# Scores and row maxima from two-part float32r q and k, two heads in the row halves of the array

## The chip, the cores and the metric

The kernel runs on one core of one Trainium2 chip. The metric is the device time of one launch, in microseconds (us); less is better.

## The reference, cut to what matters

```python
# x: (4, 1024, 256) f32; 16 heads of 16 dimensions; feed-forward width 1024
xn = _layernorm(x)
qkv = xn @ w_attn + b_attn                      # q, k, v: (4, 16, 1024, 16)
q, k = _apply_rope(q, cos, sin), _apply_rope(k, cos, sin)
scores = einsum('bhtd,bhsd->bhts', q, k)
scores = where(causal, scores, -inf)
attn = softmax(scores, axis=-1) * E ** (-0.5)
o = einsum('bhts,bhsd->bhtd', attn, v)
s = o.transpose(0, 2, 1, 3).reshape(B, T, E) @ w_proj + b_proj
g = silu( (silu(xn @ Wg.T) * (xn @ Wu.T)) @ Wd.T )   # Wg, Wu, Wd from int32, zero point and scale
out = x + s * g
```

## The kernel before

For each of 4 batches the kernel works through 4 groups of 4 heads, 16 groups in all. A group has 12 steps, one for each pair of a half of the query tokens (512) and a block of 128 keys; blocks on the diagonal are narrower (512, 384, 256, 128 query tokens). At each of the 48 positions (step, head) TensorE makes one tile of transposed scores of this group (`ks` against `qs`, with two extra rows that subtract the row maximum), ScalarE takes its exponential into `prob`, TensorE makes one tile of plain scores of the next group for its row maxima (`pe_mx`), VectorE reduces that tile (`dve_mx`), and TensorE runs one or more matmuls of the feed-forward part (`pe_gated`). At the end of each step TensorE multiplies the previous step's `prob` with the values (`pe_pv`). After the 12 steps comes a tail: the projection of q and k of the group three ahead (`pe_p`), the transposition of the maxima (`pe_ct`) and the down projection (`pe_down`). q and k are split into three bf16 parts and scores are summed over six products of parts in one contraction of 96 rows (98 with the shift); each engine runs in program order, and semaphores tie them.

Of the kernel before, what the change touches and what calls it, by code (L numbers as in the profile page):

```python
# [18 lines left out]
GH = 4  # L19
# [8 lines left out]
MX_TILES = [(c, i, h) for c, tiles in ((0, (2, 3, 1, 0, 4, 5, 6, 7)), (1, (7, 6, 5, 4))) for i in tiles for h in range(GH)]  # L28
# [3 lines left out]
LT_STEPS = (8, 10)  # L32
# [3 lines left out]
TERMS = 6  # L36
KROWS = TERMS * D
PARTS = 3
CPARTS = 2
UNITS = 4  # L40
# [17 lines left out]
BANK_ST, BANK_MX, BANK_PV, BANK_G, BANK_U, BANK_X = 0, 2, 4, 5, 6, 7  # L58
# [15 lines left out]
assert NMX == NPOS  # L74
# [31 lines left out]
def build(nc, x, w_attn, b_attn, w_proj, b_proj, gate_w, gate_scale, up_w, up_scale, down_w, down_scale,  # L106
# [3 lines left out]
    with ctx:  # L110
# [10 lines left out]
        causal = sb("causal", [P, CH], BF16)  # L121
# [20 lines left out]
        qf = sb("qf", [P, NC, CH])  # L142
        qks = sb("qks", [P, PARTS, T], BF16)
        qs = [sb(f"qs{i}", [KROWS + CPARTS, GH, T], BF16) for i in range(2)]
        ks = [sb(f"ks{i}", [KROWS + CPARTS, GH, T], BF16) for i in range(2)]
# [6 lines left out]
        mx = sb("mx", [P, GH, NJ])  # L152
        cs = sb("cs", [P, CPARTS, GH * NJ], BF16)
        ct = sb("ct", [CPARTS * GH * NJ, P], BF16)
# [29 lines left out]
        bank = [ctx.enter_context(nc.psum_tensor(f"bank{i}", [P, CH], F32)) for i in range(8)]  # L184
        scratch = nc.dram_tensor("qk_parts", (2, P, PARTS, T), BF16, kind="Internal").ap()
# [16 lines left out]
        ones_done = sem("ones_done")  # L202
        wd_scaled = sem("wd_scaled")
# [15 lines left out]
        p_read = sem("p_read")  # L219
        hi_done = sem("hi_done")  # L220
        rest_done = sem("rest_done")
        mid_done = sem("mid_done")
# [5 lines left out]
        v_read = sem("v_read")  # L228
        mx_done = sem("mx_done")
# [35 lines left out]
        EXP0, MXR0, PV0, O0, PAIR0 = 2, 2, PR, 1, NC  # L265
# [9 lines left out]
        def store_parts(sp, g, par):  # L275
            sp.wait_ge(split_done, count(NC * (g + 1)))
            sp.dma_start(scratch[par], qks[:, :, :]).then_inc(qks_out, 16)
            sp.wait_ge(qks_out, count(16 * (g + 1)))

        def load_half(sp, par, side, c, done):  # L280


            dst = (qs, ks)[side][par]
            parts = scratch[par, side * GH * D:(side + 1) * GH * D].rearrange("(h d) a t -> a d h t", h=GH)
            for row, part in enumerate(((0, 0, 0, 1, 1, 2), (0, 1, 2, 0, 1, 0))[side]):
                sp.dma_start(dst[row * D:(row + 1) * D, :, c * CH:(c + 1) * CH],
                             parts[part, :, :, c * CH:(c + 1) * CH]).then_inc(done[par], 16)

        def load_shift(sp, g, par):

            sp.wait_ge(ct_read, count(g + 1))
            for a in range(CPARTS):
                sp.dma_start(qs[par][KROWS + a:KROWS + a + 1, :, :].rearrange("o h (i c) -> o (h i) c", c=P),
                             ct[a * GH * NJ:(a + 1) * GH * NJ, :]).then_inc(ct_in, 16)
# [39 lines left out]
        def _(sp):  # L334
# [19 lines left out]
            sp.dma_start(di, down_w.rearrange("(n p) h -> p n h", p=P)).then_inc(down_in, 16)  # L354
            for g in range(2):
# [12 lines left out]
        def pool_rest(pool, g, c):  # L368
            pool.wait_ge(hi_done, count(NC * g + c + 1))
            nc.gpsimd.tensor_tensor(qf[:, c, :], qf[:, c, :], qks[:, 0, c * CH:(c + 1) * CH], ALU.subtract).then_inc(rest_done, 1)  # L370

# [3 lines left out]

        def pool_low(pool, g, c):
            pool.wait_ge(mid_done, count(NC * g + c + 1))
            nc.gpsimd.tensor_tensor(qks[:, 2, c * CH:(c + 1) * CH], qf[:, c, :], qks[:, 1, c * CH:(c + 1) * CH],
                                    ALU.subtract).then_inc(split_done, 1)
# [23 lines left out]
        def pool_batch(pool, b, last):  # L403
            for s in range(SLOTS):
                g = SLOTS * b + s
                for k in range(NSTEP):
# [7 lines left out]
                    if not (last and s >= SLOTS - 2):  # L414
                        if k < NC:
                            pool_rest(pool, g + 2, k)
                        if 4 <= k < 4 + NC:
                            pool_low(pool, g + 2, k - 4)
                    if s == 1 and not last and 4 <= k < 8:
                        for t in range(2 * k - 8, 2 * k - 6):  # L420
                            pool_row(pool, b + 1, t)
# [15 lines left out]
        def _(pool):  # L437
# [6 lines left out]
            nc.gpsimd.affine_select(out=causal[:, CH - P:CH], in_=causal[:, CH - P:CH], compare_op=ALU.is_ge, fill=LOWEST,  # L444
# [16 lines left out]
            for par in range(2):  # L461
                pool.wait_ge(pool_step, 4 + par)
                nc.gpsimd.memset(ks[par][KROWS:KROWS + CPARTS, :, :], 1.0).then_inc(pool_step, 1)
            pool.wait_ge(pool_step, 6)
            pool.wait_ge(rope_done, 2)
            nc.gpsimd.memset(vals_all[:, :], float(E) ** 0.5).then_inc(ones_done, 1)
# [3 lines left out]
            for g in range(2):  # L470
                for c in range(NC):
                    pool_rest(pool, g, c)
# [16 lines left out]
        def act_p(act, g, s, n, c):  # L489

            act.wait_ge(p_done, count(NC * g + n + 1))
            act.wait_ge(split_done, count(NC * g))
            nc.scalar.activation(qf[:, c, :], bank[BANK_G + c][:, :], ACT.Identity, bias=bqk[:, s:s + 1]).then_inc(p_read, 1)  # L493

        def act_high(act, g, c):
            act.wait_ge(p_read, count(NC * (g + 1)))
            if c == 0:
                act.wait_ge(qks_out, count(16 * g))
            nc.scalar.activation(qks[:, 0, c * CH:(c + 1) * CH], qf[:, c, :], ACT.Copy).then_inc(hi_done, 1)

        def act_mid(act, g, c):
            act.wait_ge(rest_done, count(NC * g + c + 1))
            nc.scalar.activation(qks[:, 1, c * CH:(c + 1) * CH], qf[:, c, :], ACT.Copy).then_inc(mid_done, 1)
# [8 lines left out]
        def act_ct(act, g):  # L512
            act.wait_ge(ct_done, count(g + 1))
            act.wait_ge(ct_in, count(16 * CPARTS * g))
            nc.scalar.activation(ct[:, :], bank[BANK_X][:, :].bitcast(BF16)[0:CPARTS * GH * NJ, 0:P], ACT.Copy).then_inc(ct_read, 1)
# [18 lines left out]
        def act_batch(act, b, last):  # L534
            for s in range(SLOTS):
                g = SLOTS * b + s
                for k in range(NSTEP):
                    _, n = step_tokens(k)
                    for h in range(GH):
# [4 lines left out]
                        nc.scalar.activation(prob[:, k % PR, h, 0:n], bank[BANK_ST + i % 2][:, 0:n], ACT.Exp).then_inc(exp_done, 1)  # L544
# [11 lines left out]
                        if not (last and s >= SLOTS - 2):  # L556
                            if k == 0 and h % 2:
                                act_high(act, g + 2, h // 2)
                            if k in (2, 3) and h == 3:
                                act_mid(act, g + 2, k - 2)  # L560
# [8 lines left out]
                        if s == 1 and not last and k - 1 in LT_STEPS and h == 1:  # L569
                            if k - 1 == LT_STEPS[0]:  # L570
# [4 lines left out]
                            act_lt(act, b + 1, LT_STEPS.index(k - 1), BANK_X)  # L575
                more = not (last and s >= SLOTS - 3)
                act_hid(act, g, UNITS - 1)
                if s == 1 and not last:
# [4 lines left out]
                order = CHUNKS_AT[s]  # L583
                if more:
                    act_p(act, g + 3, (s + 3) % SLOTS, 0, order[0])
                if not (last and s == SLOTS - 1):
                    act_ct(act, g + 1)
                if more:
                    act_p(act, g + 3, (s + 3) % SLOTS, 1, order[1])
# [7 lines left out]
        def _(act):  # L597
# [7 lines left out]
            for c in range(NC):  # L605
                act_p(act, 0, 0, c, c)
# [9 lines left out]
            for g in range(1, 3):  # L616
                for c in range(NC):
                    act_p(act, g, g, c, c)
# [15 lines left out]
        def pe_p(pe, s, c):  # L634

            for k in range(KT):
                for n, (x_part, w_part) in enumerate(SPLIT_TERMS):
                    mm = nc.tensor.matmul(bank[BANK_G + c][:, :], wqk[:, w_part, k, s, :], xnT[:, x_part, k, c * CH:(c + 1) * CH],  # L638
# [12 lines left out]
        def mx_bank(m, first):  # L651

            return bank[m % 4] if first else bank[BANK_MX + m % 2]

        def pe_mx(pe, g, m, par, first=False):

            c, i, h = MX_TILES[m]
            n = min((i + 1) * P - c * CH, CH)
            if not first:
                pe.wait_ge(mx_read, count(NMX * g + m + 1))  # L660
            elif m >= 4:
                pe.wait_ge(mx_read, MXR0 + m - 4 + 1)
            nc.tensor.matmul(mx_bank(m, first)[:, 0:n], qs[par][0:KROWS, h, i * P:(i + 1) * P],  # L663
                             ks[par][0:KROWS, h, c * CH:c * CH + n], start=True, stop=True).then_inc(mx_done, 1)

        def pe_ct(pe, g):
            pe.wait_ge(cs_done, count(g + 1))
            pe.sem_inc(held_pe, 1)
            nc.tensor.transpose(bank[BANK_X][:, :].bitcast(BF16)[0:CPARTS * GH * NJ, 0:P],
                                cs[:, :, :].rearrange("p a n -> p (a n)"), identb[:, :]).then_inc(ct_done, 1)  # L670
# [33 lines left out]
        def pe_gated(pe, b, s, unit, f):  # L704
# [484 lines left out]
```

## Time and profile before

| | us |
|---|---|
| time, median of 3 runs (lowest, highest) | 975.27 (974.75, 975.87) |
| span of the profiled execution, whose own time isn't listed apart from these runs | 973.1 |
| TensorE matmul busy (PE) | 883.9 (91%) |
| VectorE busy (DVE) | 701.9 (72%) |
| ScalarE busy (ACT) | 508.1 (52%) |
| GpSimd busy (POOL) | 326.6 (34%) |
| chain of work that ended last | PE 71%, DVE 15%, issue 9% |

Busy time is the time in which an engine had an instruction running; matmuls overlap in the pipeline, so the mean duration of one is longer than the time from one to the next. L746 is the matmul of the transposed scores, L663 that of the scores for the maxima, L721 the feed-forward matmuls, L687 prob times values, L699 the down projection, L638 the projection of q and k. L965 is VectorE's masked maximum (with a second instruction that reads the result back), L968 its plain maximum.

### The profile page before, as it was taken

The page shows a single profiled execution, that of the slowest core. Times are in us where ns is not written, and L with a number is a line of the kernel's source. Part 1 is how long each engine was busy: PE and PEld are TensorE (multiplying, and loading weights), DVE is VectorE, ACT ScalarE, POOL GpSimd, SP SyncE. Part 2 cuts the span into 40 slices and gives each one's busy share as a digit, 9 for nine tenths or more (in the row PEclk, how much of TensorE's full clock was granted, in tenths as well). Part 3 has the DMA queues.
Part 4 walks back from the last instruction along what each step waited for, and adds up shares of the span by engine and source line. Part 5 has one row for each costly group of instructions (what it writes and reads, how often), then busy time and mean ns, then how long its engine had stood idle before and what let it go on. Part 6 is the DMA issues. An engine that isn't in the chain of part 4 may idle for free.

```text
span 973.1 us, 19596 instructions
## 1 busy us (share of the span) xinstructions
PE 883.9 (91%) x5256; PEld 474.3 (49%) x5256; DVE 701.9 (72%) x1859; ACT 508.1 (52%) x1063; POOL 326.6 (34%) x351
## 2 busy tenths in 40 slices
PE   0677999999999899989999899999999999999996
PEld 0551445453638435453646535463545646453535
DVE  7878777858686786868586786858586886868424
ACT  0320666656462564747473374647475384746470
POOL 6230324523231522723332322714242323322233
PEclk9995899999999899999999899999999999999998
DMA  7241211121111211121111211211111111120001
GB/s 211 79 133 28 80 31 34 66 77 66 35 66 36 89 66 34 66 78 66 34 62 39 90 66 35 66 59 69 43 57 37 58 66 34 66 77 1 2 1 44
DMA packets 53427, 57.11 MB, mean 59 GB/s; under 512 B 10689, under 2 KB 50497, under 8 KB 53314
## 3 DMA queue, kind: packets, MB, share of 16 engines
q1 hardware_dynamic: 53314, 55.75, 17.9%
q8 instruction: 53, 0.87, 0.4%
q14 instruction: 60, 0.49, 0.2%
HBM read 38.68 MB, written 16.78 MB: 57 GB/s over the span
## 4 chain that ended last, share of the span: by engine, by line
PE 71%; DVE 15%; issue 9%; POOL 1%; DVEq 1%; ACT 1%; DMA 1%; POOLq 0%; SPq 0%; ACTq 0%
PE bank L721 15%; PE bank L687 13%; PE bank L663 12%; PE bank L746 12%; PE bank L699 9%; PE bank L638 5%; DVE mx L968 3%; PE bank L819 2%; DVE mx L965 2%; DVE bank L965 2%; DVE o_rows L986 1%; PE bank L647 1%; PE bank L631 1%; DVE stats L889 1%; DMA xin<-in_L_attn_x 1%
## 5 line engine op out<-in xcount | busy, mean ns | idle before, releaser
L544 ACT ACTIVATE prob<-bank 128x512 f32<-128x512 f32 (+3 forms) x768 | 362.4, 491 | 302.4 <-PE bank L746 290.7
L663 PE MATMUL bank<-ks,qs 96*128 96x512 bf16 (+3 forms) x768 | 261.0, 342 | 23.6 <-DVE mx L965 15.1
L746 PE MATMUL bank<-qs,ks 98*128 98x512 bf16 (+3 forms) x768 | 262.0, 341 | 3.6 <-DMA qs<-ct 3.2
L412 POOL TENSOR_SCALAR_AFFINE_SELECT prob<-prob 128x512 f32<-128x512 f32 x128 | 81.3, 635 | 458.1 <-ACT prob L544 458.1
L746 PEld LDWEIGHTS bank<-qs,ks 98*128 98x128 bf16 x768 | 75.0, 98 | 239.1 <-ACT prob L544 128.1
L968 DVE TENSOR_REDUCE mx<-bank 128x1 f32<-128x512 f32 x256 | 167.3, 683 | 28.8 <-PE bank L663 28.7
L687 PE MATMUL bank<-prob,vals 128*32 128x512 f32 (+3 forms) x1536 | 163.6, 498 | 0.6 <-POOL prob L412 0.6
L965 DVE CUSTOM_DVE_ANT_0 bank<-bank,causal,mx 128x512 f32<-128x512 f32 (+3 forms) x256 | 137.9, 556 | 32.6 <-PE bank L663 24.8
L965 DVE CUSTOM_DVE_ANT_0 bank<-bank,causal 128x384 f32<-128x384 f32 (+3 forms) x256 | 124.7, 504 | 34.6 <-PE bank L663 25.7
L663 PEld LDWEIGHTS bank<-ks,qs 96*128 96x128 bf16 x768 | 75.7, 99 | 76.0 <-DVE mx L965 49.1
L374 POOL TENSOR_TENSOR hid<-gated,hid 128x512 fp32r<-128x512 f32 x64 | 82.8, 1294 | 85.3 <-ACT hid L510 85.2
L721 PE MATMUL bank<-xnT,wu 128*128 128x512 f32 x192 | 104.5, 547 | 0.0
L721 PE MATMUL bank<-xnT,wg 128*128 128x512 f32 x192 | 103.3, 553 | 1.2 <-DVE th L1066 1.0
L699 PE MATMUL bank<-wd,hid 128*128 128x256 f32 x768 | 98.2, 288 | 5.3 <-ACT qf L493 2.8
L721 PE MATMUL bank<-xnF,wu 128*128 128x512 f32 x192 | 101.3, 538 | 0.0
L699 PEld LDWEIGHTS bank<-wd,hid 128*128 128x128 f32 x768 | 96.8, 194 | 8.2 <-issue 7.3
L721 PE MATMUL bank<-xnF,wg 128*128 128x512 f32 x192 | 98.0, 530 | 0.0
L965 DVE DVE_READ_ACCUMULATOR2_ANT mx<- 128x1 f32 x512 | 72.7, 142 | 0.0
L1051 DVE TENSOR_TENSOR gacc<-bank,gacc 128x512 f32<-128x512 f32 x16 | 11.1, 692 | 63.5 <-PE bank L699 63.5
L638 PE MATMUL bank<-xnT,wqk 128*128 128x512 f32 x192 | 55.5, 429 | 0.5 <-DVE xnT L926 0.5
L687 PEld LDWEIGHTS bank<-prob,vals 128*32 128x32 f32 x1536 | 30.2, 108 | 52.7 <-issue 38.1
L1016 DVE SCALAR_TENSOR_TENSOR gated<-th,bank 128x512 f32<-128x512 f32 x64 | 43.6, 680 | 17.1 <-ACT th L555 9.0
(103 smaller groups left out, 922.7 us busy)
## 6 DMA issues: line engine op xcount, KB each, us to landing
qk_parts<-qks SPq DMA_DIRECT2D x16, 768.0 KB, 3.3
qs<-qk_parts SPq DMA_DIRECT2D x192, 64.0 KB, 2.3
ks<-qk_parts SPq DMA_DIRECT2D x192, 64.0 KB, 2.3
xin<-in_L_attn_x SPq DMA_DIRECT2D x8, 1024.0 KB, 5.5
out_y<-xin SPq DMA_DIRECT2D x16, 256.0 KB, 2.2
prob<-in_L_ffn_gate_w SPq DMA_DIRECT2D x1, 1024.0 KB, 7.1
prob<-in_L_ffn_up_w SPq DMA_DIRECT2D x1, 1024.0 KB, 9.4
gacc<-in_L_ffn_down_w SPq DMA_DIRECT2D x1, 1024.0 KB, 4.8
```

The source lines that it names most:

```text
L374: nc.gpsimd.tensor_tensor(hid[:, 1, unit, :], gated[:, :], hid[:, 0, unit, :].bitcast(F32), ALU.subtract).then_inc(hid_low_done, 1)
L412: nc.gpsimd.affine_select(out=own, in_=own, compare_op=ALU.is_ge, fill=0.0, base=0, pattern=[[0, GH], [1, P]], channel_multiplier=-1).then ...
L544: nc.scalar.activation(prob[:, k % PR, h, 0:n], bank[BANK_ST + i % 2][:, 0:n], ACT.Exp).then_inc(exp_done, 1)
L638: mm = nc.tensor.matmul(bank[BANK_G + c][:, :], wqk[:, w_part, k, s, :], xnT[:, x_part, k, c * CH:(c + 1) * CH], start=(k == 0 and n == 0) ...
L663: nc.tensor.matmul(mx_bank(m, first)[:, 0:n], qs[par][0:KROWS, h, i * P:(i + 1) * P], ks[par][0:KROWS, h, c * CH:c * CH + n], start=True, ...
L687: mm = nc.tensor.matmul(bank[BANK_PV][32 * h:32 * h + 32, at:at + n], vals_all[:, v_at:v_at + BLK], prob[:, k % PR, h, 0:n], start=(j == 0 ...
L699: mm = nc.tensor.matmul(bank[BANK_G + m][:, i * E:(i + 1) * E], hid[:, h_part, unit, tokens], wd[:, w_part, UNITS * (s % 2) + unit, :], st ...
L721: mm = nc.tensor.matmul(dst[:, :], w[:, w_part, kt, t * P:(t + 1) * P], rows, start=(f % half == 0), stop=(f % half == half - 1))
L746: nc.tensor.matmul(bank[BANK_ST + i % 2][:, 0:n], ks[par][:, h, j * P:(j + 1) * P], qs[par][:, h, first:first + n], start=True, stop=True) ...
L965: nc.vector.tensor_tensor_reduce(src, src, causal[:, CH - n:CH], 1.0, dst if c else LOWEST, ALU.add, ALU.max, dst).then_inc(mx_read, 1)
L968: nc.vector.tensor_reduce(dst, src, AX.X, ALU.max).then_inc(mx_read, 1)
L1016: nc.vector.scalar_tensor_tensor(out=gated[:, :], in0=th[:, :], scalar=1.0, in1=bank[BANK_G][:, :], op0=ALU.add, op1=ALU.mult).then_inc(g_ ...
```

## The change

q and k are kept as two float32r parts (high and low) instead of three bf16 parts, and a score is the sum of three products of parts: 48 rows of contraction, 50 with the shift. Two heads stand in one tile of 128 partitions, one from row 0, one from row 64, and their matmuls go to two banks, in pairs. The causal mask of a diagonal block is added by TensorE (identity times a 128x128 mask, accumulated in the bank); VectorE takes the maxima of both heads with one instruction over two banks. Transposed scores have three banks instead of two; the scores for the maxima have two banks, which one pair fills. The projections of the tail go to these two banks instead of the feed-forward's. ScalarE writes the high part straight from the projection and VectorE the low part; the passes of ScalarE and GpSimd over the bf16 parts are gone. The core of the diff:

```diff
+HP = GH // 2
+ROWG = P // 2
-TERMS = 6
+TERMS = 3
-PARTS = 3
+PARTS = 2
-BANK_ST, BANK_MX, BANK_PV, BANK_G, BANK_U, BANK_X = 0, 2, 4, 5, 6, 7
+NST = 3
+BANK_ST, BANK_MX, BANK_X, BANK_PV, BANK_G, BANK_U = 0, 3, 4, 5, 6, 7
+P_BANKS = (BANK_MX, BANK_MX + 1)
...
-        qs = [sb(f"qs{i}", [KROWS + CPARTS, GH, T], BF16) for i in range(2)]
-        ks = [sb(f"ks{i}", [KROWS + CPARTS, GH, T], BF16) for i in range(2)]
+        qs = [sb(f"qs{i}", [P, HP, T], F32R) for i in range(2)]
+        ks = [sb(f"ks{i}", [P, HP, T], F32R) for i in range(2)]
...
-        def mx_bank(m, first):
-
-            return bank[m % 4] if first else bank[BANK_MX + m % 2]
+        def mx_banks(m, first):
+
+            return st[:, 0:2, :] if first and m % 2 else mb[:, :, :]
 
         def pe_mx(pe, g, m, par, first=False):
 
-            c, i, h = MX_TILES[m]
+            c, i, pair = MX_TILES[m]
             n = min((i + 1) * P - c * CH, CH)
+            diag = (i + 1) * P <= (c + 1) * CH
+            dst = mx_banks(m, first)
             if not first:
-                pe.wait_ge(mx_read, count(NMX * g + m + 1))
-            elif m >= 4:
-                pe.wait_ge(mx_read, MXR0 + m - 4 + 1)
-            nc.tensor.matmul(mx_bank(m, first)[:, 0:n], qs[par][0:KROWS, h, i * P:(i + 1) * P],
-                             ks[par][0:KROWS, h, c * CH:c * CH + n], start=True, stop=True).then_inc(mx_done, 1)
+                pe.wait_ge(mx_read, count(NMX * g + m))
+            elif m >= 2:
+                pe.wait_ge(mx_read, m - 1)
+            for r in range(2):
+                at = r * ROWG
+                mm = nc.tensor.matmul(dst[:, r, 0:n], qs[par][at:at + KROWS, pair, i * P:(i + 1) * P],
+                                      ks[par][at:at + KROWS, pair, c * CH:c * CH + n], start=True, stop=not diag,
+                                      skip_group_check=True)
+            if diag:
+
+                for r in range(2):
+                    mm = nc.tensor.matmul(dst[:, r, n - P:n], identb[:, :], causal[:, :], start=False, stop=True,
+                                          skip_group_check=True)
+            mm.then_inc(mx_done, 1)
...
-                    for h in range(GH):
-                        i = GH * k + h
-
-                        pe.wait_ge(exp_done, count(NPOS * g + i + 1))
-                        nc.tensor.matmul(bank[BANK_ST + i % 2][:, 0:n], ks[par][:, h, j * P:(j + 1) * P],
-                                         qs[par][:, h, first:first + n], start=True, stop=True).then_inc(st_done, 1)
-                        if not (last and s == SLOTS - 1):
-                            pe_mx(pe, g + 1, i, 1 - par)
-                        for n_f in GATED_AT[i]:
-                            pe_gated(pe, b, s, n_f // GATED, n_f % GATED)
+                    for pair in range(HP):
+                        p = HP * k + pair
+
+                        pe.wait_ge(exp_done, count(NPOS * g + 2 * p + 1))
+                        for r in range(2):
+                            at = r * ROWG
+                            nc.tensor.matmul(bank[BANK_ST + (2 * p + r) % NST][:, 0:n], ks[par][at:at + KDIM, pair, j * P:(j + 1) * P],
+                                             qs[par][at:at + KDIM, pair, first:first + n], start=True, stop=True).then_inc(st_done, 1)
+                        if not (last and s == SLOTS - 1):
...
+                            pe_mx(pe, g + 1, p, 1 - par)
+                        for n_f in GATED_AT[2 * p] + GATED_AT[2 * p + 1]:
+                            pe_gated(pe, b, s, n_f // GATED, n_f % GATED, last)
                     if k:
                         pe_pv(pe, b, s, k - 1)
...
+                if more:
+                    pe.wait_ge(mx_read, count(NMX * (g + 2)))
+                    pe_p(pe, (s + 3) % SLOTS, order[0], P_BANKS[0])
...
+        def dve_low(dve, g, s, n, c, p_bank):
+            dve.wait_ge(hi_done, count(NC * g + n + 1))
+            nc.vector.scalar_tensor_tensor(out=qks[:, 1, c * CH:(c + 1) * CH], in0=bank[p_bank][:, :], scalar=bqk[:, s:s + 1],
+                                           in1=qks[:, 0, c * CH:(c + 1) * CH].bitcast(F32), op0=ALU.add,
+                                           op1=ALU.subtract).then_inc(split_done, 1)
...
         def dve_mx(dve, g, m, first=False):
-            c, i, h = MX_TILES[m]
+            c, i, pair = MX_TILES[m]
             n = min((i + 1) * P - c * CH, CH)
-            src = mx_bank(m, first)[:, 0:n]
-            dst = mx[:, h, i:i + 1]
             dve.wait_ge(mx_done, count(NMX * g + m + 1))
-            if i * P < (c + 1) * CH:
-
-                if c:
-                    dve.wait_ge(mx_read, count(MXR0 + NMX * g + MX_TILES.index((0, i, h)) + 1))
-                dve.sem_inc(held_dve, 1)
-                nc.vector.tensor_tensor_reduce(src, src, causal[:, CH - n:CH], 1.0, dst if c else LOWEST,
-                                               ALU.add, ALU.max, dst).then_inc(mx_read, 1)
-            else:
-                nc.vector.tensor_reduce(dst, src, AX.X, ALU.max).then_inc(mx_read, 1)
+            nc.vector.tensor_reduce(mx[:, c, :, pair, i], mx_banks(m, first)[:, :, 0:n], AX.X, ALU.max).then_inc(mx_read, 1)
```

## Rows read from the trace of the kernel before

**Rows 1.** Chain of work, one full step: start us, duration us, engine, tile, line.

```profile
278.55 0.99 PE bank L687 x8
...
282.37 0.99 PE bank L687 x8
```

**Rows 2.** Instructions in time: start us, duration us, engine, line, tiles; idle before, releaser.

```profile
268.84 0.38 PE L663 MATMUL bank<-ks,qs 96*128 96x512 bf16 x1
...
269.25 2.73 DVE L968 TENSOR_REDUCE mx<-bank 128x1 f32<-128x512 f32 x4 [0.89 <-PE bank L663]
...
275.82 2.54 DVE L968 TENSOR_REDUCE mx<-bank 128x1 f32<-128x512 f32 x4
...
276.56 0.10 PEld L663 LDWEIGHTS bank<-ks,qs 96*128 96x128 bf16 x1 [0.19 <-DVE mx L968]
```

**Rows 3.** Costliest groups, VectorE's masked maximum: count, busy us, mean ns, idle before.

```profile
L965 DVE CUSTOM_DVE_ANT_0 bank<-bank,causal,mx 128x512 f32<-128x512 f32 (+3 forms) x256 | 137.9, 556 | 32.6 <-PE bank L663 24.8
...
L965 DVE CUSTOM_DVE_ANT_0 bank<-bank,causal 128x384 f32<-128x384 f32 (+3 forms) x256 | 124.7, 504 | 34.6 <-PE bank L663 25.7
```

More of the change, by code:

```diff
@@ L26 @@
 NPOS = NSTEP * GH
-MX_TILES = [(c, i, h) for c, tiles in ((0, (2, 3, 1, 0, 4, 5, 6, 7)), (1, (7, 6, 5, 4))) for i in tiles for h in range(GH)]
+HP = GH // 2
+ROWG = P // 2
+MX_TILES = [(c, i, pair) for c, tiles in ((0, (2, 3, 1, 0, 4, 5, 6, 7)), (1, (7, 6, 5, 4))) for i in tiles for pair in range(HP)]
 NMX = len(MX_TILES)
@@ L71, in step_tokens @@
     return first, (c + 1) * CH - first
-assert NMX == NPOS
+assert 2 * NMX == NPOS and NPOS % NST == 0
 class Turn:
@@ L183, in build @@
         z = (gated, th)
-        bank = [ctx.enter_context(nc.psum_tensor(f"bank{i}", [P, CH], F32)) for i in range(8)]
-        scratch = nc.dram_tensor("qk_parts", (2, P, PARTS, T), BF16, kind="Internal").ap()
+        st = ctx.enter_context(nc.psum_tensor("st", [P, NST, CH], F32))
+        mb = ctx.enter_context(nc.psum_tensor("mb", [P, 2, CH], F32))
+        bank = [st[:, i, :] for i in range(NST)] + [mb[:, i, :] for i in range(2)]
+        bank += [ctx.enter_context(nc.psum_tensor(f"bank{i}", [P, CH], F32)) for i in range(NST + 2, 8)]
+        scratch = nc.dram_tensor("qk_parts", (2, P, PARTS, T), F32, kind="Internal").ap()
         w_in = sem("w_in")
@@ L283, in load_half @@
             dst = (qs, ks)[side][par]
[L284 to L287, printed above, removed]
+            parts = scratch[par, side * GH * D:(side + 1) * GH * D].rearrange("(p m d) a t -> a m d p t", p=HP, m=2)
+            for m in range(2):
+                for row, part in enumerate(((0, 1, 0), (0, 0, 1))[side]):
+                    at = m * ROWG + row * D
+                    sp.dma_start(dst[at:at + D, :, c * CH:(c + 1) * CH].bitcast(F32),
+                                 parts[part, m, :, :, c * CH:(c + 1) * CH]).then_inc(done[par], 16)
         def load_shift(sp, g, par):
@@ L292, in load_shift @@
             for a in range(CPARTS):
-                sp.dma_start(qs[par][KROWS + a:KROWS + a + 1, :, :].rearrange("o h (i c) -> o (h i) c", c=P),
-                             ct[a * GH * NJ:(a + 1) * GH * NJ, :]).then_inc(ct_in, 16)
+                for m in range(2):
+                    at, n = m * ROWG + KROWS + a, HP * NJ
+                    sp.dma_start(qs[par][at:at + 1, :, :].bitcast(F32).rearrange("o p (i c) -> o (p i) c", c=P),
+                                 ct[(2 * a + m) * n:(2 * a + m + 1) * n, :]).then_inc(ct_in, 16)
         def sp_batch(sp, b, last):
@@ L413, in pool_batch @@
                                                 pattern=[[0, GH], [1, P]], channel_multiplier=-1).then_inc(mask_done, 1)
[L414 to L420, printed above, removed]
+                    if s == 1 and not last and 1 <= k < 5:
+                        for t in range(2 * k - 2, 2 * k):
                             pool_row(pool, b + 1, t)
@@ L461, in _ @@
             for par in range(2):
-                pool.wait_ge(pool_step, 4 + par)
-                nc.gpsimd.memset(ks[par][KROWS:KROWS + CPARTS, :, :], 1.0).then_inc(pool_step, 1)
-            pool.wait_ge(pool_step, 6)
+                for m in range(2):
+                    at = m * ROWG + 2 * D
+                    nc.gpsimd.memset(ks[par][at:at + 2 * D, :, :].bitcast(F32), 1.0).then_inc(k_ones, 1)
             pool.wait_ge(rope_done, 2)
+            pool.wait_ge(k_ones, 4)
             nc.gpsimd.memset(vals_all[:, :], float(E) ** 0.5).then_inc(ones_done, 1)
@@ L543, in act_batch @@
                             act.wait_ge(pv_done, count(NSTEP * g + k + 1))
-                        nc.scalar.activation(prob[:, k % PR, h, 0:n], bank[BANK_ST + i % 2][:, 0:n], ACT.Exp).then_inc(exp_done, 1)
+                        nc.scalar.activation(prob[:, k % PR, h, 0:n], bank[BANK_ST + i % NST][:, 0:n], ACT.Exp).then_inc(exp_done, 1)
                         if k % 3 == 1 and h == 1:
@@ L555, in act_batch @@
                             nc.scalar.activation(th[:, :], bank[BANK_G][:, :], ACT.Tanh, scale=gsh[:, t:t + 1]).then_inc(th_done, 1)
[L556 to L560, printed above, removed]
                         if h == 3 and s == 0 and k in KEEP_STEPS:
@@ L568, in act_batch @@
                             act_tanh(act, b, 0, k // 3, th[:, :])
-                        if s == 1 and not last and k - 1 in LT_STEPS and h == 1:
-                            if k - 1 == LT_STEPS[0]:
+                        if s == 1 and not last and k in LT_STEPS and h == 1:
+                            if k == LT_STEPS[0]:
                                 act.wait_ge(p_done, count(NC * SLOTS * (b + 1)))
@@ L702, in pe_down, with pe_gated @@
             mm.then_inc(dn_done, 1)
-        def pe_gated(pe, b, s, unit, f):
+        def pe_gated(pe, b, s, unit, f, last):
             g = SLOTS * b + s
@@ L713, in pe_gated @@
                     pe.wait_ge(g_read if f == 0 else h_done, count(UNITS * g + unit + FREE))
+                    if f and s == 1 and not last and 3 * unit in LT_STEPS:
+                        pe.wait_ge(lt_read, count(4 * (b + 1) + LT_STEPS.index(3 * unit) + 1))
                 elif s:
@@ L757, in pe_batch @@
                             pe.wait_ge(xn_done, count(NJ * (b + 2)))
-                            pe.wait_ge(ct_read, count(g + 1))
-                        else:
-                            pe.wait_ge(lt_read, count(4 * (b + 1) + u))
-                        pe_lt(pe, b + 1, u, BANK_X)
+                        pe.wait_ge(h_done, count(UNITS * g + k // 3 + FREE))
+                        pe_lt(pe, b + 1, u, BANK_U)
+                    for pair in range(HP):
[5 more added lines that the diff above has]
+                                             qs[par][at:at + KDIM, pair, first:first + n], start=True, stop=True).then_inc(st_done, 1)
+                        if not (last and s == SLOTS - 1):
+                            if s == 0 and p == 0:
+                                pe.wait_ge(z_done, count(4 * b + FREE))
+                            if p == 0 and not (last and s >= 2):
+                                pe.wait_ge(split_done, count(NC * (g + 3)))
+                            pe_mx(pe, g + 1, p, 1 - par)
+                        for n_f in GATED_AT[2 * p] + GATED_AT[2 * p + 1]:
+                            pe_gated(pe, b, s, n_f // GATED, n_f % GATED, last)
+                    if k:
+                        pe_pv(pe, b, s, k - 1)
                 more = not (last and s >= SLOTS - 3)
                 order = CHUNKS_AT[s]
+                if more:
+                    pe.wait_ge(mx_read, count(NMX * (g + 2)))
+                    pe_p(pe, (s + 3) % SLOTS, order[0], P_BANKS[0])
                 if s == 1 and not last:
-                    pe.wait_ge(lt_read, count(4 * (b + 1) + 2))
                     pe_lt(pe, b + 1, 2, BANK_X)
@@ L769, in pe_batch @@
                     pe_lt(pe, b + 1, 3, BANK_G)
-                if more:
-                    if order[0] == 1:
-                        pe.wait_ge(h_done, count(UNITS * (g + 1) + FREE))
-                    else:
-                        pe.wait_ge(g_read, count(UNITS * (g + 1) + FREE))
-                    pe_p(pe, (s + 3) % SLOTS, order[0])
-                if not (last and s == SLOTS - 1):
-                    pe.wait_ge(ct_read, count(g + 1))
-                    if s == 0:
-                        pe.wait_ge(z_done, count(4 * b + FREE))
-                    if s == 1 and not last:
-                        pe.wait_ge(lt_read, count(4 * (b + 1) + 3))
+                if not (last and s == SLOTS - 1):
+                    pe.wait_ge(h_done, count(UNITS * (g + 1) + FREE))
                     pe_ct(pe, g + 1)
                 pe_pv(pe, b, s, NSTEP - 1)
-                pe.wait_ge(h_done, count(UNITS * (g + 1) + FREE))
                 if s == 1 and not last:
@@ L787, in pe_batch @@
                 if more:
-                    pe_p(pe, (s + 3) % SLOTS, order[1])
+                    pe_p(pe, (s + 3) % SLOTS, order[1], P_BANKS[1])
+                pe.wait_ge(h_done, count(UNITS * (g + 1) + FREE))
                 for m in range(KT):
-                    if more:
-                        pe.wait_ge(p_read, count(NC * (g + 3) + (m + 1 if order[0] == 0 else NC)))
+                    if m and not (last and s == SLOTS - 1):
+                        pe.wait_ge(ct_read, count(g + 2))
                     pe_down(pe, g, s, m)
@@ L809, in pe_batch @@
                     pe.wait_ge(v_read, count(NJ * (b + 1) + 2 * (u + 2)))
-                if u == 2 and last:
-                    pe.wait_ge(ct_read, count(g + 1))
                 if u == 3:
@@ L864, in _ @@
                 pe.wait_ge(v_read, 2 * (c + 2))
-                pe_p(pe, 2, c)
+                pe_p(pe, 2, c, BANK_G + c)
             pe.wait_ge(wd_scaled, 4)
             pe.wait_ge(credit, 5)
-            pe.wait_ge(q0_in[0], 16 * TERMS)
-            pe.wait_ge(k0_in[0], 16 * TERMS)
-            for m in range(4 * GH):
+            pe.wait_ge(q0_in[0], 16 * LOADS)
+            pe.wait_ge(k0_in[0], 16 * LOADS)
+            pe.wait_ge(v_read, NJ)
+            for m in range(4 * HP):
                 pe_mx(pe, 0, m, 0, True)
-            pe.wait_ge(qk1_in[0], 16 * 2 * TERMS)
-            for m in range(4 * GH, NMX):
+            pe.wait_ge(qk1_in[0], 16 * 2 * LOADS)
+            for m in range(4 * HP, NMX):
                 pe_mx(pe, 0, m, 0, True)
@@ L1008, in dve_batch @@
                         i = GH * k + h
-                        if not (last and s == SLOTS - 1):
-                            dve_mx(dve, g + 1, i)
+                        if not (last and s == SLOTS - 1) and h % 2 == 0:
+                            dve_mx(dve, g + 1, i // 2)
                         unit = k // 3
@@ L1024, in dve_batch @@
                             dve_turn(dve, g - 1, s - 1, 1)
-                        if s == 1 and not last and k - 1 in LT_STEPS and h == 2:
-                            dve_lt(dve, b + 1, LT_STEPS.index(k - 1), BANK_X)
+                        if s == 1 and not last and k in LT_STEPS and h == 1:
+                            dve_lt(dve, b + 1, LT_STEPS.index(k), BANK_U)
                         if s == 2 and (k, h) == (5, 2):
@@ L1040, in dve_batch @@
                     dve_cs(dve, g + 1)
+                more = not (last and s >= SLOTS - 3)
+                order = CHUNKS_AT[s]
+                if more:
+                    dve_low(dve, g + 3, (s + 3) % SLOTS, 0, order[0], P_BANKS[0])
                 if s == 1 and not last:
@@ L1120, in _ @@
                 nc.vector.tensor_scalar(w.bitcast(F32), w, -ZERO_POINT, None, ALU.add).then_inc(w_conv, 1)
-            for part in (dve_high, dve_mid, dve_low):
-                for c in range(NC):
-                    part(dve, 0, c)
+            for c in range(NC):
+                dve_low(dve, 0, 0, c, c, BANK_G + c)
             dve.wait_ge(down_in, 16)
@@ L1137, in _ @@
                                                op0=ALU.mult, op1=ALU.mult).then_inc(wd_scaled, 1)
-            for part in (dve_high, dve_mid, dve_low):
-                for c in range(NC):
-                    part(dve, 1, c)
+            for c in range(NC):
+                dve_low(dve, 1, 1, c, c, BANK_G + c)
             dve.wait_ge(ones_done, 1)
@@ L1143, in _ @@
                 dve_v(dve, 0, u, x_bank)
+            for c in range(NC):
+                dve_low(dve, 2, 2, c, c, BANK_G + c)
+            dve.wait_ge(mx_set, 1)
             for m in range(NMX):
```

133 lines of the change are left out of this document (52 added, 81 removed).

## The prediction

> Inside the 12 steps TensorE sets the pace. A full step of 512 columns takes 3.82 us from one prob-times-values block to the next: 0.99 us for that block and 0.236 us for each of the other twelve matmuls [rows 1]. If two row halves run at once, the four score and four maximum matmuls of a step cost about half, and a full step of TensorE falls to about 2.9 us.
>
> I don't expect to see that saving, because the change gives up a buffer. One pair fills both banks of the maxima, so the next pair's matmuls wait until VectorE has read the last. A round then costs 0.41 us from matmul to reduction, about 1.2 us for two heads (0.635 us for one in the run of four), and 0.10 us back to TensorE [rows 2]: about 1.7 us. Across the end of a step TensorE itself needs four 0.236 us slots and the 0.99 us block, 1.9 us, and 2.1 us if turning the array between row halves and whole rows costs 0.1 us twice. A full step is thus 3.6 to 3.8 us, as before. Diagonal pairs, 16 of the 24 in a group, gain the mask matmuls inside the same round, about 0.2 us as an estimate; since narrow steps were shorter before, they lose. I put a group at 0 to 4 us longer, near 2 us, in 15 groups: +30 us.
>
> Before the loop the first maxima lie on the path by VectorE alone, 16.4 us of masked maxima in a group [rows 3] plus the plain ones, and the bf16 splitting goes; I credit 14 us. The sum is 975 + 30 - 14, about 991 us.
>
> The strongest way to the other side is that the array turns freely and masks hide behind TensorE's other work, so that the steps keep their length and the start's gain remains: 961 us. If row halves did not overlap, it would be near 1050 us.
>
> I predict 991 us, between 952 and 1035. Chances: faster 0.35, within 0.2% 0.06, slower 0.59.

## The result, and the profile after

The change made the kernel slower by about 6%.

| | before | after |
|---|---|---|
| time, median of 4 runs, us | 975.57 | 1038.12 |
| ratio to before, 95% interval | | 1.0625, 1.0597 to 1.0652 |
| span of the profiled execution, us | 973.1 | 1033.3 |
| first transposed scores of the loop, us from the start | 97.98 | 92.63 |
| a typical group (the fourth), us | 49.7 | 53.6 |
| last group, which has no maxima to make, us | 41.4 | 44.0 |
| VectorE busy, us | 701.9 | 650.9 |
| TensorE matmul busy, us | 883.9 | 926.3 |

The group rows leave out what some groups do besides, for the next batch or for the end of a batch. The start became 5.4 us shorter, the last group 2.6 us longer, and the 15 groups with maxima 62.8 us longer in sum, 4.2 us each on average (2.8 us at the least, 5.5 to 7.0 us where a group also prepares the next batch). One execution of a later experiment, the kernel without the mask, took 1027.1 us at a granted clock of 0.937 where its others had 0.96, and is left out of that experiment's median. VectorE has less to do than before and yet stands more often on the path that sets the end. From the page of after, the chain that ended last, by engine and by line (before: PE 71%, DVE 15%, and 7% for the three entries of VectorE's maxima):

```profile
PE 63%; DVE 21%; issue 9%; POOL 3%; DMA 2%; SPq 1%; ACT 1%; DVEq 1%; POOLq 0%; ACTq 0%
DVE mx L942 14%; PE bank L718 12%; PE bank L682 12%; PE mb L651 9%; PE bank L694 9%; PE st L752 8%; PE mb L657 5%; PE mb L622 4%; PE bank L811 2%; POOL xin L391 1%; DVE gated L997 1%; SPq L298 1%; DVE o_rows L962 1%; DVE gated L992 1%; DMA qk_parts<-qks 1%
```

L942 is the maximum over two banks, L651 the score matmuls for it, L657 the mask, L752 the transposed scores, L718 the feed-forward matmuls, L682 prob times values, L694 the down projection. The page's group that answers to [rows 3]:

```profile
L942 DVE TENSOR_REDUCE mx<-mb 128x2 f32<-128x768 f32 (+2 forms) x372 | 354.8, 954 | 211.0 <-PE mb L657 145.1
```

VectorE stands idle for 211 us in front of these maxima, and a mask matmul ends 145 us of that. In the fourth group alone, first before (256.0 to 305.7 us) and then after (263.3 to 316.9 us), the chain has by line:

```profile
by line: PE bank L721 19.8%; PE bank L687 18.9%; PE bank L663 17.2%; PE bank L746 16.8%; PE bank L699 12.1%; PE bank L638 6.4%; issue 3.6%; DVE mx L965 1.7%; DVE o_rows L986 1.2%; DVE bank L965 1.2%; PE bank L669 0.4%; DVEq L964 0.2%; DVEq
by line: DVE mx L942 17.6%; PE bank L682 16.8%; PE bank L718 14.8%; PE mb L651 13.2%; PE bank L694 10.8%; PE st L752 9.7%; PE mb L657 6.6%; PE mb L622 6.0%; issue 2.9%; DVE gated L992 1.3%; PE bank L664 0.2%; DVEq L991 0.1%; DVEq L941 0.1%
```

VectorE's maxima hold 1.4 us of the chain of this group before (2.9% of 49.7) and 9.4 us after (17.6% of 53.6): nearly all of the wait came with the change. Now one full step as the chain of after has it, from one prob-times-values block to the next (start us, duration us, engine, tile, line); it answers to [rows 1]:

```profile
288.35 0.99 PE bank L682 x8
289.35 0.43 PE st L752 x2
289.78 0.26 PE mb L651 x2
290.06 1.24 DVE mx L942
291.34 0.51 PE mb L651 x2
291.84 0.66 PE bank L718 x2
292.50 0.99 PE bank L682 x8
```

The step takes 4.15 us (292.50 - 288.35) where it took 3.82. Before, the chain stayed on TensorE; now it runs over VectorE in the middle. The same step in the timeline (start us, duration us, engine, line, tiles; idle before, releaser), which answers to [rows 2]:

```profile
289.62 0.40 PE L651 MATMUL mb<-ks,qs 48*128 48x512 f32 x2
...
289.94 0.30 PEld L718 LDWEIGHTS bank<-xnF,wu 128*128 128x128 f32 x2 [0.37 <-issue]
289.95 0.73 PE L718 MATMUL bank<-xnF,wu 128*128 128x512 f32 x2
290.06 1.23 DVE L942 TENSOR_REDUCE mx<-mb 128x2 f32<-128x1024 f32 x1 [1.10 <-PE mb L651]
290.61 0.51 PE L752 MATMUL st<-qs,ks 50*128 50x512 f32 x2
...
291.34 0.51 PE L651 MATMUL mb<-ks,qs 48*128 48x512 f32 x2 [0.23 <-DVE mx L942]
291.77 0.30 PEld L718 LDWEIGHTS bank<-xnF,wu 128*128 128x128 f32 x2 [0.25 <-issue]
```

From one pair of maxima matmuls to the next inside the step it is 1.72 us (291.34 - 289.62): 0.44 us to the reduction, 1.23 us of reduction, 0.05 us back. TensorE's own work in that stretch is 0.33 us for the pair, 0.66 us for two feed-forward matmuls and 0.34 us for the next pair of transposed scores, 1.33 us; the rest is waiting. The weights of a matmul are loaded into the array before it runs (PEld); those of the feed-forward (289.94) load no earlier than their matmul starts (289.95).

### The profile page after: what moved, and what is told of

The parts are those of the page before. It is cut to its first block, busy times and chain, and to the rows that moved or that the text cites. A ratio compares the mean times of both kernels' runs of the same rounds, so it can differ in the third digit from the quotient of the medians.

```text
span 1033.3 us, 18038 instructions
## 1 busy us (share of the span) xinstructions
PE 926.3 (90%) x5768; PEld 500.0 (48%) x5768; DVE 650.9 (63%) x999; ACT 458.9 (44%) x1007; POOL 259.1 (25%) x293
## 4 chain that ended last, share of the span: by engine, by line
PE 63%; DVE 21%; issue 9%; POOL 3%; DMA 2%; SPq 1%; ACT 1%; DVEq 1%; POOLq 0%; ACTq 0%
DVE mx L942 14%; PE bank L718 12%; PE bank L682 12%; PE mb L651 9%; PE bank L694 9%; PE st L752 8%; PE mb L657 5%; PE mb L622 4%; PE bank L811 2%; POOL xin L391 1%; DVE gated L997 1%; SPq L298 1%; DVE o_rows L962 1%; DVE gated L992 1%; DMA qk_parts<-qks 1%
## 5 line engine op out<-in xcount | busy, mean ns | idle before, releaser
L533 ACT ACTIVATE prob<-st 128x512 f32<-128x512 f32 (+3 forms) x768 | 335.7, 492 | 414.7 <-PE st L752 412.1
L942 DVE TENSOR_REDUCE mx<-mb 128x2 f32<-128x768 f32 (+2 forms) x372 | 354.8, 954 | 211.0 <-PE mb L657 145.1
L651 PE MATMUL mb<-ks,qs 48*128 48x384 f32 (+2 forms) x744 | 154.1, 411 | 42.9 <-DVE mx L942 39.8
L752 PE MATMUL st<-qs,ks 50*128 50x512 f32 (+3 forms) x768 | 171.7, 443 | 4.8 <-DMA qs<-ct 4.4
L752 PEld LDWEIGHTS st<-qs,ks 50*128 50x128 f32 x768 | 72.2, 185 | 191.8 <-issue 96.6
L682 PE MATMUL bank<-prob,vals 128*32 128x512 f32 (+3 forms) x1536 | 163.6, 498 | 0.8 <-POOL prob L418 0.8
L651 PEld LDWEIGHTS mb<-ks,qs 48*128 48x128 f32 x744 | 72.2, 191 | 93.1 <-DVE mx L942 86.7
L694 PE MATMUL bank<-wd,hid 128*128 128x256 f32 x768 | 98.1, 289 | 2.7 <-POOL hid L385 2.7
L694 PEld LDWEIGHTS bank<-wd,hid 128*128 128x128 f32 x768 | 97.3, 197 | 4.7 <-issue 3.4
L657 PE MATMUL mb<-causal,identb 128*128 128x128 bf16 x496 | 72.5, 229 | 0.0
L718 PE MATMUL bank<-xnT,wg 128*128 128x512 f32 x192 | 72.1, 458 | 0.0
L718 PE MATMUL bank<-xnT,wu 128*128 128x512 f32 x192 | 69.9, 446 | 0.0
L718 PE MATMUL bank<-xnF,wg 128*128 128x512 f32 x192 | 68.8, 440 | 0.0
L718 PE MATMUL bank<-xnF,wu 128*128 128x512 f32 x192 | 68.5, 438 | 0.0
L682 PEld LDWEIGHTS bank<-prob,vals 128*32 128x32 f32 x1536 | 30.2, 108 | 64.7 <-issue 45.5
L657 PEld LDWEIGHTS mb<-causal,identb 128*128 128x128 bf16 x496 | 28.4, 98 | 46.7 <-issue 34.2
L997 DVE SCALAR_TENSOR_TENSOR gated<-bank,gus,gated 128x512 f32<-128x512 f32 x64 | 47.5, 742 | 4.7 <-PE bank L718 4.7
L622 PE MATMUL mb<-xnT,wqk 128*128 128x512 f32 x156 | 43.5, 414 | 5.7 <-DVE xnT L919 5.7
L499 ACT ACTIVATE hid<-gated 128x512 fp32r<-128x512 f32 x64 | 40.4, 632 | 15.2 <-DVE gated L997 15.1
## 6 DMA issues: line engine op xcount, KB each, us to landing
out_y<-xin SPq DMA_DIRECT2D x16, 256.0 KB, 2.2
```

What stands on the lines that cost most here:

```text
L622: mm = nc.tensor.matmul(bank[p_bank][:, :], wqk[:, w_part, k, s, :], xnT[:, x_part, k, c * CH:(c + 1) * CH], start=(k == 0 and n == 0), st ...
L651: mm = nc.tensor.matmul(dst[:, r, 0:n], qs[par][at:at + KROWS, pair, i * P:(i + 1) * P], ks[par][at:at + KROWS, pair, c * CH:c * CH + n], ...
L657: mm = nc.tensor.matmul(dst[:, r, n - P:n], identb[:, :], causal[:, :], start=False, stop=True, skip_group_check=True)
L682: mm = nc.tensor.matmul(bank[BANK_PV][32 * h:32 * h + 32, at:at + n], vals_all[:, v_at:v_at + BLK], prob[:, k % PR, h, 0:n], start=(j == 0 ...
L694: mm = nc.tensor.matmul(bank[BANK_G + m][:, i * E:(i + 1) * E], hid[:, h_part, unit, tokens], wd[:, w_part, UNITS * (s % 2) + unit, :], st ...
L718: mm = nc.tensor.matmul(dst[:, :], w[:, w_part, kt, t * P:(t + 1) * P], rows, start=(f % half == 0), stop=(f % half == half - 1))
```

## Experiments

Two theories and a side cause stood against each other: the wait for VectorE's reading of a pair whose two banks are the only ones (W), the array's turns between row halves and whole rows, with TensorE bound by its own slots (T), and the mask matmuls (M). A turn is the change from matmuls in row halves to matmuls over whole rows of the array. Every run had 4 timed executions; medians are given, ratios are to the kernel before on the same chip.

### Short maximum

```diff
-            nc.vector.tensor_reduce(mx[:, c, :, pair, i], mx_banks(m, first)[:, :, 0:n], AX.X, ALU.max).then_inc(mx_read, 1)
+            nc.vector.tensor_reduce(mx[:, c, :, pair, i], mx_banks(m, first)[:, :, 0:64], AX.X, ALU.max).then_inc(mx_read, 1)
```

> The changed kernel, but VectorE's maximum reads only the first 64 columns of each of the two banks, so the row maxima are not over all keys: nearly all of VectorE's part of a round is left out. Theory W (the wait for VectorE's reading of the pair is what costs): the 1.72 us round between the two pairs of a full step falls to TensorE's own 1.32 us, the full step from 4.15 to about 3.65 us, a group gets about 3.5 us shorter, and the time falls from 1038 to about 985 us. Theory T (the array's turns between row halves and whole rows, with TensorE bound by its own slots): the time stays above 1020 us.

Measured: 957.2 us, ratio 0.9802 (0.9769 to 0.9834). A full step in its timeline, from one prob-times-values block (L682) to the next:

```profile
265.88 1.06 PE L682 MATMUL bank<-prob,vals 128*32 128x512 f32 x8
...
267.22 0.40 PE L651 MATMUL mb<-ks,qs 48*128 48x512 f32 x2
...
267.55 0.73 PE L718 MATMUL bank<-xnF,wu 128*128 128x512 f32 x2
267.66 0.29 DVE L942 TENSOR_REDUCE mx<-mb 128x2 f32<-128x128 f32 x1 [2.04 <-PE mb L651]
268.21 0.51 PE L752 MATMUL st<-qs,ks 50*128 50x512 f32 x2
...
268.55 0.41 PE L651 MATMUL mb<-ks,qs 48*128 48x512 f32 x2
...
268.88 0.73 PE L718 MATMUL bank<-xnF,wu 128*128 128x512 f32 x2
...
269.55 1.06 PE L682 MATMUL bank<-prob,vals 128*32 128x512 f32 x8
```

The stretch between the pairs is TensorE's 1.33 us (268.55 - 267.22), and the step 3.67 us (269.55 - 265.88). Theory W holds, and by more than expected: 81 us instead of 53. A group of this run takes 48.9 us, 4.7 less than in the changed kernel; 15 groups give 70 us, and the start is 6.6 us shorter too. That group is only 0.8 us shorter than before the change (49.7): with VectorE's reading cut short, the changed TensorE work is hardly shorter than the old one.

### Short maximum and no row halves

```diff
-                mm = nc.tensor.matmul(dst[:, r, 0:n], qs[par][at:at + KROWS, pair, i * P:(i + 1) * P],
-                                      ks[par][at:at + KROWS, pair, c * CH:c * CH + n], start=True, stop=not diag,
+                mm = nc.tensor.matmul(dst[:, r, 0:n], qs[par][0:ROWG + KROWS, pair, i * P:(i + 1) * P],
+                                      ks[par][0:ROWG + KROWS, pair, c * CH:c * CH + n], start=True, stop=not diag,
...
-                            nc.tensor.matmul(bank[BANK_ST + (2 * p + r) % NST][:, 0:n], ks[par][at:at + KDIM, pair, j * P:(j + 1) * P],
-                                             qs[par][at:at + KDIM, pair, first:first + n], start=True, stop=True).then_inc(st_done, 1)
+                            nc.tensor.matmul(bank[BANK_ST + (2 * p + r) % NST][:, 0:n], ks[par][:, pair, j * P:(j + 1) * P],
+                                             qs[par][:, pair, first:first + n], start=True, stop=True).then_inc(st_done, 1)
```

The constants that GpSimd writes into these tiles before the loop are adapted.

> As the run with the short maximum, and in addition no row halves: each score matmul contracts over all rows of the tile (128, or 112 for the maxima), so both tiles of a pair hold the sum of two heads' scores; the count and width of the matmuls stay, the array is never split by rows. Theory T: what the pairing gains (0.33 instead of about 0.47 us for a pair of score matmuls) is given back by the turns (0.66 instead of 0.47 us for the two feed-forward matmuls behind them), so that the time lies within 1.5% of the run with the short maximum alone. Rival (turns are cheap, the halves really save half): two pairs of matmuls per round get 0.46 us longer in sum, 24 rounds in 15 groups, about 160 us slower than that run.

Measured: 990.2 us, ratio 1.0148 (1.0117 to 1.0179): 33 us, or 3.4%, above the short maximum with row halves. That is outside the 1.5% that I gave theory T, and far from the 160 us of its rival: row halves are worth something, but a fifth of what they should be. Of the 33 us, 5.4 lie before the first transposed scores of the loop (91.42 instead of 86.03 us). TensorE's granted clock was not the same in the two, 0.984 over the run instead of 0.963; the fourth group, at 1.00 (2.4 GHz) in both, takes 52.0 against 48.9 us. Its timeline:

```profile
276.08 0.63 PE L652 MATMUL mb<-ks,qs 112*128 112x512 f32 x2
...
276.32 0.42 PEld L719 LDWEIGHTS bank<-xnF,wg 128*128 128x128 f32 x2
276.55 0.63 PE L719 MATMUL bank<-xnF,wg 128*128 128x512 f32 x2
...
276.79 0.42 PEld L753 LDWEIGHTS st<-qs,ks 128*128 128x128 f32 x2
277.02 0.62 PE L753 MATMUL st<-qs,ks 128*128 128x512 f32 x2
...
277.47 0.63 PE L652 MATMUL mb<-ks,qs 112*128 112x512 f32 x2
```

Here every two matmuls of 512 columns take 0.45 to 0.47 us, and the weights load 0.23 us ahead of their matmul. With row halves a pair takes 0.33 us, and the two feed-forward matmuls behind it 0.66 us: 0.13 us is won on each pair and 0.20 us lost at each turn.

### No mask

```diff
-                                      ks[par][at:at + KROWS, pair, c * CH:c * CH + n], start=True, stop=not diag,
+                                      ks[par][at:at + KROWS, pair, c * CH:c * CH + n], start=True, stop=True,
...
-            if diag:
-
-                for r in range(2):
-                    mm = nc.tensor.matmul(dst[:, r, n - P:n], identb[:, :], causal[:, :], start=False, stop=True,
-                                          skip_group_check=True)
```

> The changed kernel without the matmuls that add the causal mask to the tiles for the maxima (the maxima run over masked keys too). Theory M (the mask on TensorE lies on the path): a diagonal step of full width falls from 4.45 to 4.15 us, eight of twelve steps get 0.2 to 0.3 us shorter, 15 groups: 1038 falls to about 1000 us. Rival (the mask hides in the wait for VectorE): less than 10 us.

Measured: 1008.1 us, ratio 1.0346 (1.0302 to 1.0390), 30 us below the changed kernel. The mask lies on the path, with about four fifths of the gain expected. The full-width diagonal step falls from 4.45 to 4.15 us, as expected. The two blocks of prob times values that bound this step in the timeline of this run (start us, duration us):

```profile
286.44 1.07 PE L677 MATMUL bank<-prob,vals 128*32 128x512 f32 x8
...
290.59 1.06 PE L677 MATMUL bank<-prob,vals 128*32 128x512 f32 x8
```

The same step in the chain of the changed kernel, 292.50 to 296.95, with both masks in it and the reduction behind the first:

```profile
292.50 0.99 PE bank L682 x8
...
294.17 0.23 PE mb L657 x2
294.43 1.24 DVE mx L942
295.71 0.50 PE mb L651 x2
296.21 0.22 PE mb L657 x2
...
296.95 0.99 PE bank L682 x8
```

In steps where nothing waits for VectorE, the mask costs little: with the short maximum the full-width step with masks takes 3.80 us and the one without 3.67, 0.07 us a pair. It is dear where the reduction waits for it.

### One maximum per head

```diff
-            nc.vector.tensor_reduce(mx[:, c, :, pair, i], mx_banks(m, first)[:, :, 0:n], AX.X, ALU.max).then_inc(mx_read, 1)
+            for r in range(2):
+                dve.wait_ge(mx_done, count(2 * NMX * g + 2 * m + 1 + r))
+                nc.vector.tensor_reduce(mx[:, c, r, pair, i:i + 1], mx_banks(m, first)[:, r, 0:n], AX.X, ALU.max).then_inc(mx_read, 1)
```

TensorE waits in front of each of the pair's matmuls for that bank alone.

> The changed kernel with one VectorE maximum per head, each of the two banks given back by itself: the first matmul of the next pair starts while VectorE reads the second bank. The computation is the whole one. Theory W: a round is 2 x 0.64 us of VectorE at most, below TensorE's own slots, so the full step falls to 3.7 us and the time to between 985 and 1000 us although VectorE has more instructions. Theory T: the time stays above 1025 us.

Measured: 1042.7 us, ratio 1.0681 (1.0646 to 1.0716). The expectation failed: nothing came back. Timeline:

```profile
289.00 2.62 DVE L945 TENSOR_REDUCE mx<-mb 128x1 f32<-128x512 f32 x4 [0.20 <-PE mb L651]
...
289.90 0.94 PE L651 MATMUL mb<-ks,qs 48*128 48x512 f32 x2
...
290.34 0.18 PEld L651 LDWEIGHTS mb<-ks,qs 48*128 48x128 f32 x1 [0.41 <-DVE mx L945]
...
290.77 0.73 PE L720 MATMUL bank<-xnF,wg 128*128 128x512 f32 x2
```

VectorE now reads without a gap, four heads in 2.62 us, but TensorE stops in the middle of the second pair until the second bank is free, and the pair that took 0.33 us holds it for 0.87 us (290.77 - 289.90). The wait moved by one matmul, and the full step stayed at 4.2 us. This left open whether VectorE was too slow or the pairs stood too close together.

### Even order

```diff
-                        for n_f in GATED_AT[2 * p] + GATED_AT[2 * p + 1]:
+                        for n_f in (sum(GATED_AT[GH * k:GH * k + GH], []) if pair == 0 else []):
```

> The changed kernel with one thing moved: all four feed-forward matmuls of a step stand behind its first pair of score tiles, none behind the second, so that both stretches between two pairs for the maxima hold about as much TensorE work (1.8 and 1.7 us instead of 1.3 and 2.3). VectorE's work is as in the changed kernel and the computation is the whole one. Theory W, in the form that the wait comes from the uneven order and not from VectorE's throughput: the wait all but disappears, the full step falls from 4.15 to about 3.55 us and the time from 1038 to between 970 and 990 us, less about 10 us that the feed-forward may wait for VectorE because it comes earlier. Rival (VectorE cannot read the pairs any faster than it does): above 1025 us.

Measured: 1005.7 us, ratio 1.0314 (1.0269 to 1.0358), 32 us below the changed kernel, but not the 50 to 70 expected. Timeline of a full step:

```profile
281.27 1.06 PE L682 MATMUL bank<-prob,vals 128*32 128x512 f32 x8 [0.20 <-DVE o_rows L962]
...
282.60 0.46 PE L651 MATMUL mb<-ks,qs 48*128 48x512 f32 x2
...
283.10 1.23 DVE L942 TENSOR_REDUCE mx<-mb 128x2 f32<-128x1024 f32 x1
...
284.46 0.42 PE L651 MATMUL mb<-ks,qs 48*128 48x512 f32 x2
...
284.81 1.06 PE L682 MATMUL bank<-prob,vals 128*32 128x512 f32 x8
284.92 1.23 DVE L942 TENSOR_REDUCE mx<-mb 128x2 f32<-128x1024 f32 x1 [0.60 <-PE mb L651]
```

The full step takes 3.54 us (the one behind it 3.64) with VectorE's maxima as long as before, so part of the wait came from where the pairs stand in TensorE's order. Masked full-width steps only fall from 4.45 to 4.08 us, as the mask stands in front of the reduction in every round, and a step in which VectorE has other work between two maxima still waits: one takes 3.91 us, and 2.97 us with the short maximum added (the next experiment). A group takes 50.9 us (53.6 in the changed kernel, 48.9 with the short maximum).

### Even order and short maximum

> The same order and the short maximum (VectorE reads only 64 columns of each bank, so the row maxima are not over all keys). No round waits for VectorE in either run, so against the short maximum alone, at 957 us, the order saves one turn of the array a step, the one into the feed-forward matmuls behind the second pair. Theory T puts a turn at 0.20 us (0.66 instead of 0.46 us for two feed-forward matmuls): full step 3.66 to 3.46 us, 12 steps in 15 groups 36 us, about 922 us. If a turn costs nothing: 957 us.

Both edits above together. Measured: 943.2 us, ratio 0.9675 (0.9641 to 0.9708): 14 us below the short maximum alone, not 36. The full step is as expected, 3.46 us (TensorE's rows of its timeline):

```profile
260.48 1.06 PE L682 MATMUL bank<-prob,vals 128*32 128x512 f32 x8
261.48 0.50 PE L752 MATMUL st<-qs,ks 50*128 50x512 f32 x2
261.82 0.40 PE L651 MATMUL mb<-ks,qs 48*128 48x512 f32 x2
262.15 1.20 PE L718 MATMUL bank<-xnF,wg 128*128 128x512 f32 x4
263.27 0.50 PE L752 MATMUL st<-qs,ks 50*128 50x512 f32 x2
263.61 0.40 PE L651 MATMUL mb<-ks,qs 48*128 48x512 f32 x2
263.94 1.06 PE L682 MATMUL bank<-prob,vals 128*32 128x512 f32 x8
```

Four feed-forward matmuls behind one turn take 1.12 us (263.27 - 262.15), two behind one turn 0.66, so two without a turn 0.46: a turn is 0.20 us. What I had left out is that the mask matmuls use whole rows too, so a masked pair still turns the array, and the eight masked steps of a group gained only 0.05 us each.

This also divides the gain of the even order. With the short maximum, where nothing of VectorE stands in the chain of the fourth group, the order saves 14 us (957.2 to 943.2); with the whole maximum it saves 32. Taken as a sum, about 14 of the 32 us are turns and about 18 us waiting. With the even order VectorE's reading still costs 62.5 us (1005.7 against 943.2), 7.8 of them before the loop.

## Why the prediction was right in sign and wrong in size

The forecast was slower, 991 us between 952 and 1035; the kernel took 1038.1 us, against 975.6 before. The mechanism named was the right one, a wait for VectorE that eats what the paired matmuls save. The step that failed is the price of TensorE's own work: one matmul's time for each pair and 0.1 us for a turn between row halves and whole rows of the array. A pair took 0.33 to 0.43 us, and a turn 0.20 us.

The main cause of the slowdown is the wait for VectorE. A pair of heads fills both banks of the maxima, so TensorE can't begin the next pair until VectorE has read the last. With VectorE reading only 64 columns of each bank, and nothing else changed, the kernel took 957.2 us instead of 1038.1. Before the change there was little of this wait in the loop: VectorE's maxima hold 1.4 us of the chain in the fourth group before, and 9.4 us after. VectorE as a whole was not the limit, it was busy for 651 of 1033 us: with the maxima whole and only the feed-forward matmuls of a step moved behind its first pair, so that the pairs stood further apart, the kernel took 1005.7 us and a full step 3.54 to 3.64 instead of 4.15 us. Of these 32 us about 14 are turns that the new order saves, since the same move on top of the 64 columns took 957.2 to 943.2 us; about 18 us are waiting.

Point by point:

- That halving TensorE's score work would not show because a buffer is given up: right. A round of one pair (its matmuls, VectorE's reduction, and the banks given back) was put at about 1.7 us and measured 1.72 us (0.44 + 1.23 + 0.05).
- That TensorE needs 1.9 to 2.1 us from the second pair of a step, across its end, to the first pair of the next: this step failed. It took 2.43 us, and the full step 4.15 instead of 3.6 to 3.8 us. The forecast gave each pair one slot of 0.236 us, the time of one matmul before, and a turn of the array 0.1 us. A pair in row halves takes 0.33 us when its weights are loaded ahead and 0.43 us when it comes straight out of a wait; the two feed-forward matmuls behind it take 0.66 us instead of 0.47, and their weights load no earlier than they start. Across the end of a step that is 0.43 + 0.66 + 1.00 + 0.34 us. For the same reason a full step of TensorE's work alone, put at about 2.9 us if the halves run at once, came out at 3.67 us in the run in which VectorE reads 64 columns.
- That diagonal pairs lose about 0.2 us inside the same round: right in size. A full-width round with the mask took 1.95 us (293.76 to 295.71), 0.23 us more than one without. Without the mask matmuls the kernel took 1008.1 us, 30 us less.
- Together a group was put at 0 to 4 us longer, near 2, and 15 groups at 30 us: the fourth is 3.9 us longer (53.6 against 49.7), and the 15 groups are 62.8 us longer.
- That the start gains 14 us: it gained 5.4. The maxima of the first group start 10.3 us earlier (58.41 instead of 68.73), but VectorE then stands for 4.4 us in front of the third group's low parts, which wait for ScalarE, which waits for the transfer of the second group's parts out of the same tile (9.58 us of idle time on ScalarE). From the first reduction to the last it is 24.5 us in both kernels, so the maxima themselves gave nothing back there, and from there to the first transposed scores 5.8 instead of 4.2 us.
- That the last group, which makes no maxima, stays as it was: it was not in the sum, and got 2.6 us longer. No pair waits for VectorE there, and TensorE is busy for 33.5 of the first 33.7 us, so this is its own work: the transposed scores of its 12 steps took 33.5 us from the first to the last instead of 31.0, and 31.8 us with the feed-forward matmuls of a step moved together, at a granted clock of 1.00 (2.4 GHz) in all three.
- The strongest case for a faster kernel, 961 us, asked for turns that cost nothing and masks that hide behind TensorE's other work. Neither held.
- The case of 1050 us asked for row halves that don't overlap. They do in part: a pair takes 0.33 us where two matmuls over whole rows take 0.46. The time came near 1050 us by the wait and the turns.

Why the change would not have brought much even without the wait: with VectorE reading 64 columns the fourth group takes 48.9 us against 49.7 before. Both maxima and scores over whole rows of the array, in pairs of matmuls one after the other, took 990.2 us with these 64 columns, against 957.2 in row halves. So the halves save 33 us in all (3.1 us in the fourth group, where both ran at the same granted clock); if a pair took the time of one matmul and turns cost nothing, it would be some 160 us, an estimate from 0.46 us a round, 24 rounds and 15 groups. The Trainium skill says in "TensorEngine Tiling (Array Packing)", Key Properties, that changing the tiling mode drains the TensorE; the trace agrees in that a turn from row halves to whole rows is not free, at 0.20 us each here. The Trainium skill says on the same page, Performance Considerations, that tiling speeds up TensorE but not the emptying of PSUM, which may become the bottleneck after a fourfold speedup; here VectorE's reading held TensorE back with two halves already, by the 81 us between the whole and the short maximum.

What stays open: with the pairs further apart VectorE's reading still costs 62.5 us (1005.7 against 943.2 with 64 columns), 7.8 of them before the loop. How the rest divides between the two banks being the only ones, the reduction's own length and VectorE's other work between two maxima was not separated; nor was the kernel before run with a short maximum. A second pair of banks was not tried, since the transposed scores, the values and the feed-forward hold the other six.

## What to carry to other kernels

When two tiles are packed side by side so that one instruction can read both, count the buffers afterwards: a pair that fills all of them puts the producer and the reader in series, and the round (here 1.72 us) must be compared with the producer's shortest stretch between two pairs, not with its mean. Spreading the pairs evenly took 32 us off here, about 14 of them by fewer turns. Packing by row halves is worth what is left after the turns; put all work in one tiling mode together, and remember that mask or correction matmuls over whole rows turn the array as well. Returning the two banks one by one, with one maximum per head, gave nothing (1042.7 us): TensorE just stopped in front of the second.

## What was not expected of the hardware

- A turn from row halves to whole rows costs 0.20 us (two feed-forward matmuls take 0.66 us behind it, 0.46 us without). The weights of the first matmul behind it load no earlier than that matmul starts (289.94 and 289.95 us); in the run over whole rows they load 0.23 us ahead (276.32 and 276.55 us). That this is the whole of the 0.20 us is not shown.
- Two matmuls of 512 columns in the two row halves take 0.33 us together, not the 0.236 us of one. In the run with the even order two of 128 columns took 0.17 us (272.13 to 272.30) and two of 256 columns 0.22 us (270.70 to 270.92): 384 columns more take 0.16 us more; by that estimate 512 columns are 0.21 us, about the slot of one matmul, and 0.11 us are left as a fixed part. Where the fixed part comes from no run here shows.
- One reduction over two banks of 512 columns takes 1.23 us, two over one bank 1.31 us (2.62 for four): one instruction for two heads saves little.
